# First routing of a routed feed-forward layer: the row order by inverted map and gathers in the place of scatters

**Trace summary.** How to read it: one execution, slowest core, us unless ns; L and a number is a source line. 1 busy time by engine, 2 the same in 40 slices (tenths; PEclk the granted TensorE clock), 3 DMA queues, 4 the chain that set the end, 5 groups by cost and what they waited for, 6 DMA issues and landing times. The chain is left out here.

```text
span 924.0 us, 24591 instructions
## 1 busy us (share of the span) xinstructions
PE 645.6 (70%) x7913; PEld 550.7 (60%) x7914; DVE 619.1 (67%) x1740; ACT 511.0 (55%) x1007; POOL 341.6 (37%) x414
## 2 busy tenths in 40 slices
PE   5779999998554400578995998047774624799977
PEld 3469899988453300568995998035554511477765
DVE  7957777777666300477883887156667649699987
ACT  4657667766222200466883987024452249888864
POOL 6445555554545776692000000577824400000000
PEclk9899999999555555698997999568896555799999
DMA  7898878770543411451221221212200030000002
GB/s 206 96 120 113 119 106 109 111 85 0 148 128 114 133 54 45 123 149 39 71 60 32 65 65 37 66 54 69 68 23 0 1 98 0 1 1 0 0 24 68
DMA packets 94546, 64.73 MB, mean 70 GB/s; under 512 B 14304, under 2 KB 89984, under 8 KB 94336
## 3 DMA queue, kind: packets, MB, share of 16 engines
q1 hardware_dynamic: 87936, 50.78, 28.2%
q0 software_dynamic: 5376, 12.59, 4.6%
q10 hardware_dynamic: 1152, 0.33, 0.2%
HBM read 26.10 MB, written 16.60 MB: 46 GB/s over the span
## 5 line engine op out<-in xcount | busy, mean ns | idle before, releaser
L1302 POOL DMA_INDIRECT attend_rows<-ys_dram,build_slot x64 | 63.9, 998 | 180.1 <-POOLq L116 161.5
L1210 ACT ACTIVATE experts_gated<-experts_g_ps,build_gb 102x256 f32<-102x256 f32 x156 | 64.8, 467 | 102.8 <-PE experts_g_ps L1182 102.4
L401 POOL TENSOR_TENSOR front_split<-front_probs,front_split 128x512 bf16<-128x512 f32 x64 | 72.9, 1159 | 80.7 <-ACT front_probs L660 80.7
L1243 DVE SCALAR_TENSOR_TENSOR experts_z<-experts_u_ps,build_ub,experts_gated 102x256 f32<-102x256 f32 x156 | 67.8, 478 | 18.4 <-issue 9.8
L957 POOL DMA_INDIRECT xs_dram<-build_XHL,build_slot x64 | 61.5, 961 | 37.3 <-issue 19.2
L1169 PE MATMUL experts_xt_ps<-build_identB,experts_xs 128*128 128x128 bf16 x156 | 16.1, 230 | 77.1 <-issue 77.1
L1182 PE MATMUL experts_g_ps<-experts_xt,part_WG 128*102 128x256 bf16 x468 | 68.2, 285 | 1.5 <-issue 1.3
L1229 DVE COPY experts_xt<-experts_xt_ps 128x512 bf16<-128x512 bf16 x39 | 16.2, 416 | 77.2 <-PE experts_xt_ps L1169 76.9
L1194 PE MATMUL experts_y_ps<-part_WD,experts_hh 102*128 x936 | 62.2, 221 | 6.9 <-issue 4.5
L1182 PE MATMUL experts_u_ps<-experts_xt,part_WU 128*102 128x256 bf16 x468 | 66.6, 280 | 0.0
L1194 PEld LDWEIGHTS experts_y_ps<-part_WD,experts_hh 102*128 102x128 bf16 x936 | 56.9, 98 | 10.1 <-issue 8.3
(11 more groups left out here) (295 smaller groups left out, 1805.6 us busy)
## 6 DMA issues: line engine op xcount, KB each, us to landing
front_K<-front_k_planes SPq DMA_DIRECT2D x96, 128.0 KB, 4.5
front_Q<-front_q_planes SPq DMA_DIRECT2D x96, 64.0 KB, 4.3
xs_dram<-route_zeros SPq DMA_DIRECT2D x13, 384.0 KB, 5.2
experts_xs<-xs_dram SPq DMA_DIRECT2D x39, 128.0 KB, 2.7
ys_dram<-experts_ys SPq DMA_DIRECT2D x39, 128.0 KB, 2.3
experts_w<-in_L_ffn_w_dram POOLq DMA_DIRECT2D x16, 256.0 KB, 3.8
front_scores<-in_ctx_dram SPq DMA_DIRECT2D x8, 256.0 KB, 4.8
build_X<-in_x_dram SPq DMA_DIRECT2D x8, 256.0 KB, 5.2
```

The lines of the kernel that those rows point to most:

```text
L401: pool.tensor_tensor(by_half(split[w][:, 1, :], part), by_bank(probs[:, part, :]), by_half(split[w][:, 0, :], part), ALU.subtract).then_in ...
L1210: last = act.activation(gated[j][:, c * ST:(c + 1) * ST], g_ps[j][0:R0, c * ST:(c + 1) * ST], ACT.Identity, bias=one(T.gb[:, ds(e, 1), j * ...
L1243: last = dve.scalar_tensor_tensor(z[j][:, c * ST:(c + 1) * ST], u_ps[j][0:R0, c * ST:(c + 1) * ST], one(T.ub[:, ds(e, 1), j * HC + c:j * H ...
L1302: pool.indirect_dma_start(rows[g % 2][:, t, k, :], None, T.ys_dram[:, :], bass.IndirectOffsetOnAxis(ap=T.slot[:, k, g * G + t:g * G + t + ...
```

**Timings so far.**

- median of 3 runs: 928.79 us (926.69 to 929.02)
- profiled execution: time, span of its profile: 925.74 us, 924.0 us
- busy share of the span: TensorE, VectorE, ScalarE, GpSimd: 70%, 67%, 55%, 37%
- granted TensorE clock, mean: 0.817 of full
- indirect scatters on GpSimd (L957): 64, 61.5 us busy

**Task.**

```python
def _L0_ffn_ref(x, gate_w, gate_b, up_w, up_b, gp_w, gp_b, down_w, down_b):
    xf = x.reshape(-1, dim)
    scores = jax.nn.softmax(xf @ gate_w.T + gate_b, axis=-1)
    top_w, top_idx = lax.top_k(scores, 2)
    top_w = top_w / (top_w.sum(-1, keepdims=True) + 1e-20)
    comb = jnp.zeros((N, E), xf.dtype).at[jnp.arange(N)[:, None], top_idx].add(top_w)
    def step(acc, p):
        uw, ub, gw, gb, dw, db, w = p
        h = jax.nn.silu((xf @ gw.T + gb) * (xf @ uw.T + ub))
        return (acc + w[:, None] * (h @ dw.T + db), None)
...
x = x + _L0_xattn_ref(_layernorm(x), ctx, ctx, ...)
x = x + _L0_ffn_ref(_layernorm(x), ...)
x = x + _L1_xattn_ref(ctx, ctx, _layernorm(x), ...)
x = x + _L1_ffn_ref(_layernorm(x), ...)
```

**Change tried.** route0 no longer scatters rows and no longer fills the slots with zeros. It writes the 4096 rows in order to DRAM (rows_dram) and works out, for every slot, the token that belongs in it: each slot number is parted into a block of 128 and a place in the block, VectorE makes one-hot rows of both (4096 and 2496 values per partition and choice), ScalarE and GpSimd multiply the block's one-hot by the token's row and tile number, and 64 matmuls sum them in one bank. The one-hot values lie in the memory of weights that are filled later, so ScalarE's share of the weight splitting waits for the sums. Then GpSimd gathers 128 rows of a block at a time: 16 such transfers in route0, the other 62 in experts0, two for each tile, eight tiles ahead of TensorE; they take the place of the reads of xs_dram.

```diff
 TOPK = 2
 ST = 2 * P
 SLOT_TILES = (NT * TOPK + E * (ST - 1)) // ST
-ZERO_TILES = 6
-ZERO_PARTS = SLOT_TILES * ST // (ZERO_TILES * P)
+BLOCKS = SLOT_TILES * ST // P
+AHEAD = 8
@@ -890,6 +890,15 @@
+def gather_rows(pool, T, q):
+
+    for s in range(ST // P):
+        b = q * (ST // P) + s
+        pool.indirect_dma_start(T.xs[q % AHEAD][:, s, :], None, T.rows_dram[:, :],
+                                bass.IndirectOffsetOnAxis(ap=T.source[:, b:b + 1].bitcast(U32), axis=0))\
+            .then_inc(T.xs_in[q % AHEAD], 16)
+
...
+        lo_i = a.sb("lo_i", [P, TOPK * TILES], I32)
+        lo, base = (a.sb(n, [P, TOPK * TILES]) for n in ("lo", "base"))
+        blocks = a.sb("blocks", [P, BLOCKS])
+        one_lo = T.W1[:, :, :, :].rearrange("p a e f -> p (a e f)").rearrange("p (k t c) -> p k t c", k=TOPK, c=P)
+        one_hi = T.W2[:, :, :, :].rearrange("p a e f -> p (a e f)")[:, 0:TOPK * TILES * BLOCKS]\
+            .rearrange("p (k t c) -> p k t c", k=TOPK, c=BLOCKS)
+        named = [W[:, :, :, :].rearrange("p a e f -> p (a e f)")[:, 0:TILES * 2 * BLOCKS]
+                 .rearrange("p (t h c) -> p t h c", t=TILES, h=2) for W in (T.WU, T.WG)]
+        source_f = a.sb("source_f", [P, BLOCKS])
         pre_ps = a.ps("pre_ps", [P, 512])
         tot_ps = a.ps("tot_ps", [P, 512])
+        inv_ps = tot_ps[:, E * TILES:E * TILES + 2 * BLOCKS]
...
-                sp.wait_ge(zset, 1)
-                for c in range(ZERO_PARTS):
-                    sp.dma_start(T.xs_dram[c * ZERO_TILES * P:(c + 1) * ZERO_TILES * P, :].rearrange("(n p) d -> p n d", p=P),
-                                 zeros[:, :, :]).then_inc(zero_out, 16)
+                rows = T.rows_dram.rearrange("(n p) d -> p n d", p=P)
                 for e in range(E):
+                    if e == 2:
+                        for g in range(GROUPS):
+                            sp.wait_ge(sc.low, g + 1)
+                            sp.dma_start(rows[:, g * G:(g + 1) * G, :],
+                                         T.XHL[:, g * G:(g + 1) * G, :, :].rearrange("p t a d -> p t (a d)"))\
+                                .then_inc(rows_out, 16)
...
-                sp.wait_ge(zero_out, 16 * ZERO_PARTS)
 
             @block.gpsimd
             def _(pool):
-                pool.memset(zeros[:, :, :], 0.0).then_inc(zset, 1)
                 sc.pool(pool)
 
-                pool.wait_ge(zero_out, 16 * ZERO_PARTS)
-                pool.wait_ge(sc.low, GROUPS)
                 for k in range(TOPK):
-                    pool.wait_ge(slots_ready, k + 1)
-                    for t in range(TILES):
-                        pool.indirect_dma_start(
-                            T.xs_dram[:, :], bass.IndirectOffsetOnAxis(ap=T.slot[:, k, t:t + 1].bitcast(U32), axis=0),
-                            T.XHL[:, t, :, :].rearrange("p a d -> p (a d)"), None).then_inc(sent, 16)
-                pool.wait_ge(sent, 16 * TILES * TOPK)
+                    pool.wait_ge(hi_ready, k + 1)
+                    pool.tensor_tensor(named[k][:, :, 1, :], one_hi[:, k, :, :], spread(blocks[:, 0:TILES], BLOCKS), ALU.mult)\
+                        .then_inc(tile_named, 1)
+
+                pool.wait_ge(rows_out, 16 * GROUPS)
+                pool.wait_ge(source_ready, 1)
+                for q in range(AHEAD):
+                    gather_rows(pool, T, q)
...
                 pe.matmul(tot_ps[:, 0:E * TILES], T.ones[:, :], m, start=True, stop=True).then_inc(counted, 1)
+                for k in range(TOPK):
+                    pe.wait_ge(row_named, k + 1)
+                    pe.wait_ge(tile_named, k + 1)
+                    pe.wait_ge(lo_ready, k + 1)
+                    for t in range(TILES):
+                        last = pe.matmul(inv_ps, one_lo[:, k, t, :], named[k][:, t, :, :].rearrange("p h c -> p (h c)"),
+                                         start=(k == 0 and t == 0), stop=(k == TOPK - 1 and t == TILES - 1))
+                last.then_inc(inverted, 1)
                 for n in range(3 * E):
...
                 act.wait_ge(shifted_ready, 1)
                 act.activation(PR[:, :, :], sc.SC[:, :, :], ACT.Exp).then_inc(exp_ready, 1)
+                for k in range(TOPK):
+                    act.wait_ge(hi_ready, k + 1)
+                    act.activation(named[k][:, :, 0, :], one_hi[:, k, :, :], ACT.Copy, scale=T.iotaP[:, 0:1]).then_inc(row_named, 1)
+                act.wait_ge(inverted, 1)
                 for n in range(3 * E):
                     act.wait_ge(w_turned, n + 1)
                     out, src = weights(n, 0)
...
                 for k, one in ((0, one1), (1, one2)):
                     chain(dve.tensor_tensor(A[:, :, :], one[:, :, :], c3.rearrange("p e t -> p t e"), ALU.mult))
                     chain(dve.tensor_reduce(slot_f[:, k, :], A[:, :, :], AX_X, ALU.add))
-                    dve.tensor_copy(T.slot[:, k, :], slot_f[:, k, :]).then_inc(slots_ready, 1)
+                    chain(dve.tensor_copy(T.slot[:, k, :], slot_f[:, k, :]))
+                    cols = slice(k * TILES, (k + 1) * TILES)
+                    chain(dve.tensor_scalar(lo_i[:, cols], T.slot[:, k, :], P - 1, None, ALU.bitwise_and))
+                    chain(dve.tensor_copy(lo[:, cols], lo_i[:, cols]))
+                    chain(dve.tensor_tensor(base[:, cols], slot_f[:, k, :], lo[:, cols], ALU.subtract))
+                    dve.tensor_tensor(one_hi[:, k, :, :], blocks[:, :].unsqueeze(1).to_broadcast([P, TILES, BLOCKS]),
+                                      spread(base[:, cols], BLOCKS), ALU.is_equal).then_inc(hi_ready, 1)
+                    dve.tensor_tensor(one_lo[:, k, :, :], T.iotaB[:, 0:P].unsqueeze(1).to_broadcast([P, TILES, P]),
+                                      spread(lo[:, cols], P), ALU.is_equal).then_inc(lo_ready, 1)
 
                 chain(dve.tensor_tensor(reach[:, :, :], spread(first[:, :], E),
                                         begin[:, :].unsqueeze(1).to_broadcast([P, SLOT_TILES, E]), ALU.is_ge))
                 chain(dve.tensor_reduce(owner[:, :], reach[:, :, :], AX_X, ALU.add))
                 chain(dve.tensor_scalar(owner[:, :], owner[:, :], -1.0, None, ALU.add))
                 dve.tensor_copy(T.owner[:, :], owner[:, :])
+                dve.wait_ge(inverted, 1)
+                chain(dve.tensor_copy(source_f[:, :], inv_ps[:, 0:BLOCKS]))
+                chain(dve.tensor_tensor(source_f[:, :], inv_ps[:, BLOCKS:2 * BLOCKS], source_f[:, :], ALU.add))
+                chain(dve.tensor_copy(T.source[:, :], source_f[:, :]))
+                dve.sem_inc(source_ready, 1)
                 for n in range(3 * E):
                     dve.wait_ge(w_high, n + 1)
                     out, src = weights(n, 1)
...
-        RING = 8
+        RING = AHEAD
-        xs = [a.sb(f"xs{v}", [P, SUB, 2 * D], BF16) for v in range(RING)]
+        xs = T.xs
...
                 def step(q, u, _):
-                    if live(q):
-                        at_least(sp, xt_done, q - RING + 1)
-                        sp.dma_start(xs[u][:, :, :], T.xs_dram[ds(q * ST, ST), :].rearrange("(s p) d -> p s d", p=P))\
-                            .then_inc(xs_in[u], 16)
...
-                load(0)
-                for e in range(E):
+
+                def split(e):
                     if e + 1 < E:
                         at_least(pool, w_low, 2 * e)
                         load(e + 1)
...
+                load(0)
+                for q in range(RING, SLOT_TILES):
+                    pool.wait_ge(xt_done, q - RING + 1)
+                    gather_rows(pool, T, q)
+                    if q % 4 == 0:
+                        split(q // 4 - 2)
...
                     if live(p):
-                        pe.wait_ge(xs_in[ring], (p - ring) * (16 // RING) + 16)
+                        pe.wait_ge(T.xs_in[ring], (p - ring) * (16 * SUB // RING) + 16 * SUB)
-        T.xs_dram = nc.dram_tensor("xs_dram", [SLOT_TILES * ST, 2 * D], BF16, kind="Internal").ap()
+        T.rows_dram = nc.dram_tensor("rows_dram", [NT, 2 * D], BF16, kind="Internal").ap()
+            T.xs = [b.sb(f"xs{v}", [P, ST // P, 2 * D], BF16) for v in range(AHEAD)]
+            T.source = b.sb("source", [P, BLOCKS], I32)
```

More of the change, by code:

```diff
@@ L909, in route0 @@
         owner = a.sb("owner", [P, SLOT_TILES])
-        zeros = a.sb("zeros", [P, ZERO_TILES, 2 * D], BF16)
+        lo_i = a.sb("lo_i", [P, TOPK * TILES], I32)
[7 more added lines that the diff above has]
+        source_f = a.sb("source_f", [P, BLOCKS])
         pre_ps = a.ps("pre_ps", [P, 512])
         tot_ps = a.ps("tot_ps", [P, 512])
+        inv_ps = tot_ps[:, E * TILES:E * TILES + 2 * BLOCKS]
         up, gp = ([a.sb(f"{n}{v}", [R0, C0, P]) for v in range(2)] for n in ("up", "gp"))
@@ L925, in weights @@
             return (T.WU, T.WG)[n % 3][:, half, e, :], bank[:, 0:F0]
-        zset, zero_out, shifted_ready, exp_ready, chosen_ready, counted, step, slots_ready, sent = (
-            a.sem(n) for n in ("zset", "zero_out", "shifted_ready", "exp_ready", "chosen_ready", "counted", "step",
```

(12 more changed lines are left out.)

**Effect.** Run time went down by 1.8%.

The changed kernel takes 910.73 us (median, 909.6 to 913.7) and the kernel before 927.85 us; the ratio is 0.982, 95% interval 0.9804 to 0.9835. It is 17 us faster, or 1.8%: clear of the noise, but less than the 2% from which a change counts here as faster. 33 us were forecast, with a chance of 0.93 for faster, and the time lies outside the forecast range of 885 to 907 us. The profiled execution has a span of 907.6 us.

A forecast was written before the change was run, and what follows sets the result against it. GpSimd's scatter queue was taken to bound the start of experts0 at 376.3 us. Inversion to 308 us, weights to about 340, 3 us for barrier and start give 343: 33 us won, 895 us, between 885 and 907.

The forecast's parts named there:

- The scatters set the end before: Before experts0: GpSimd's 64 scatters at 1.26 us, 81 us from 283.9 us, set the end; at most 58 us to win.
- The weights take 32 us from the inversion on: After the inversion: weights can only then be split, taking 31.6 us from first to last as before, until about 340 us.
- The inversion ends near 308 us: In route0: the new chain of one-hots (to 301 us), GpSimd's work (to 302.5 us) and 32 matmuls ends near 308 us.
- VectorE's one-hot compares: In the inversion: one choice costs VectorE 2.7 us for blocks and 4.4 us for places.
- the rate of 1.1 ns per value: VectorE's compare rate, taken from 0.47 us for 312 values and 0.57 us for 408.
- The 32 matmuls: At the inversion's end: about 0.17 us each, 84 ns at clock 0.94 doubled for a lower clock, ending near 308 us.
- GpSimd's multiplication: In the inversion: 2.3 ns per value, 5.6 us for 2496 values, until 302.5 us.
- The 16 gathers run beside the weights: Before experts0: the 16 gathers take 20 us beside the splitting of the weights.
- The gathers in experts0 cost nothing: In experts0: two gathers a tile add about 41 us to GpSimd's 19 of 80 busy; it fits, nothing added.
- The rival: In experts0: gathers over twice 1.26 us make GpSimd pace tiles at about 6 us, some 938 us; slower had chance 0.05.
- the barrier and start: Between the last weight split, about 340 us, and experts0's begin near 343 us: 3 us.

**Why the forecast was right in kind and missed the size.**

The forecast was 895 us: scatters out of the way, inversion done near 308 us, weights split 32 us later, experts0 begun near 343 us, nothing lost in it. The kernel took 910.73 us.

- *The scatters set the end before: right.* 64 indirect transfers stood on GpSimd's queue at 1.26 us each, and experts0 waited for them until 376.3 us. With 32 of them left out, and nothing else, the kernel before took 883.85 us in the place of 927.78. Their leaving is the main cause of the 17 us that were won.
- *The weights take 32 us from the inversion on: this step failed.* It carried the 31.6 us that lay between the first and the last split before over as if they were all work. TensorE stood 13.2 us of them waiting for loads of expert weights. After the change the splits took 37.8 us, with 19.6 us of such waits, and the last one came at 352.3 us, 39 us behind the inversion in the place of 32. The waits view of before, from 286 to 319 us, shows the old waits:

```profile
PE route_xt_ps L980 <- DMA route_down<-in_L_ffn_down_w_dram: 8.8, 3, 4.7
PE route_xt_ps L980 <- DVE part_WU L1055: 6.5, 1, 6.5
PE route_ring L980 <- DMA route_down<-in_L_ffn_down_w_dram: 4.4, 2, 2.3
```

  The 6.5 us for VectorE don't belong to the 31.6: that wait ended at 287.3 us, 0.7 us behind the first split's start. Only two experts' loads fit, and a third is asked for when TensorE has turned the first expert. Before, TensorE did that ahead of the slots. After the change the turns stand behind the inversion's matmuls in TensorE's order, so the first turn and the third expert's load come 35 us later. The first turn, the end of the wait for VectorE and the third load's issue before, then the first turn and the third load's issue after:

```profile
277.65 0.89 PE L980 MATMUL route_xt_ps<-build_identF,route_up 102*128 102x102 f32 x4
287.28 0.91 PE L980 MATMUL route_xt_ps<-build_identF,route_gp 102*128 102x102 f32 x4 [6.53 <-DVE part_WU L1055]
280.10 0.27 SPq L942 DMA_DIRECT2D route_up<-in_L_ffn_up_w_dram  x1
...
312.99 0.89 PE L1009 MATMUL route_xt_ps<-build_identF,route_up 102*128 102x102 f32 x4
315.20 0.29 SPq L965 DMA_DIRECT2D route_up<-in_L_ffn_up_w_dram  x1
```

  Six parts are then split at once, VectorE idles 6.6 us for the third expert, and each further expert stands 4 to 6 us behind the one before it, of which TensorE waits 1.8 to 3.6 us for the load. ScalarE could not have rounded a part before the inversion's end either, since the one-hot values lie in the weights' memory; but by the code the first expert's turning needs none of that memory. Turning it ahead of the inversion was not tried. With six load buffers in the place of two, and nothing else changed, the waits fell to 2.4 us, the 24 splits took 16.0 us, and the kernel 895.49 us, 32.3 us under the kernel before. That this meets the forecast of 895 us is luck: the splits took half of the 32 us that the forecast gave them, the gathers set the start of experts0 at 341.1 us instead, and experts0 lasted 206.4 us where the forecast left it at its 202.1.
- *The inversion ends near 308 us: 5.2 us too early.* VectorE's one-hot compares were sized right (2.76 and 4.42 us against 2.7 and 4.4), though the two instructions named for the rate of 1.1 ns per value give 1.5 and 1.4 by themselves and 1.04 only by their difference. The 32 matmuls were sized nearly so (4.32 against 5.4). GpSimd's multiplication was put at 5.6 us, by the rate of another shape, and took 8.48, and VectorE's product of slots, 0.59 us before, took 4.75: the two engines held each other up. GpSimd's op starts 0.2 us behind VectorE's place compare and ends 4.2 us after it; VectorE's next instruction starts under GpSimd's and ends 0.4 us after it. When VectorE was made to wait, GpSimd's op took 4.36 us; when the multiplication was moved to VectorE, the product took 0.59 us again and experts0 began 3.0 us earlier. This fits what the Trainium skill states in "SBUF — State Buffer", sections "Who interferes with whom" and "Summary: rules for kernel authors": a VectorE instruction with two inputs in SBUF contends with a GpSimd instruction that reads SBUF, and the one that comes second waits out the whole instruction of the other. The trace agrees, with 8.48 us close to the 4.25 us of waiting plus 4.36 us of work.
- *The 16 gathers run beside the weights: right.* They took 1.25 us each and were issued by 334.9 us, 17 us before the last split. With six buffers they became the last to end. Whether they slow the weights' loads beside them was not tried.
- *The gathers in experts0 cost nothing: nearly.* GpSimd's busy time there rose from 38 to 108 us of some 203, and the stage lasts 203.9 us in the place of 202.1 (206.4 in the run with six buffers). The rival, a GpSimd that paces the tiles, did not come: it waits for TensorE's transposes again and again (39.4 us of the gathers' idle time, in their group's line).
- *The rest of the kernel:* it took 2.1 us more in the profiled execution (347.7 against 345.6 us), with unchanged code. With six buffers it took 345.5 us, so this isn't laid at the change; what made the difference between executions wasn't tried.

In sum, the start of experts0 missed its forecast of 343 us by 13 us: 5.2 from the inversion, 7 from the weights behind it, under 1 from the barrier and start, put at 3 us without a row and 3.7 us long. What came behind that start adds the other 4 us (1.8 and 2.1).

**What to carry to other kernels.**

Before a stretch of a trace is moved into a sum, look at what its engines waited for: 31.6 us of which 13 are waits for loads through two buffers is not a term that can be moved as it stands, and a change that moves the moment at which buffers come free moves every load behind it. Work that frees a buffer is best kept ahead of a long new chain in its engine's order; here the turns stood behind the inversion's matmuls. Memory lent from a later stage isn't free either: by the code the lender's work can't start until the loan is over, though what that alone cost was not measured. And a helper engine that shares reads with a busy one should be given work only where the busy one doesn't read two tensors, or the busy one should do it itself (2.76 us on VectorE against 8.48 on GpSimd here).

**What the runs showed of the hardware.**

- VectorE and GpSimd instructions that both read two tensors in on-chip memory ran one after the other: 0.59 us became 4.75 us and 4.36 us became 8.48 us under overlap. In this stretch VectorE's `TENSOR_REDUCE` and `CAST` were not seen under a GpSimd op, so nothing is said of them.
- An indirect transfer of 128 rows costs GpSimd's queue about the same as a scatter and as a gather: 961 ns each for the 64 scatters, 1036 ns each for the 78 gathers, most of them beside a busy VectorE, with 0.30 us between two that follow one another.
- The 24 turns of weights ran at a granted clock of 0.54 with waits for loads in between, and of 0.87 when most loads were there. Of the two levels, 1.2 and 2.4 GHz, TensorE had mostly the lower in the first case, with its stops of 2 to 7 us between the experts, and mostly the upper in the second, with one stop of 2.4 us.
